# Attention in seven groups beside the message turns of a graph network, with destinations spread in a pass of their own

### Which function is being tuned?

```python
def _gcn_layer(x, src, dst, norm, W, b):
    h = x @ W
    agg = segment_sum(h[src] * norm[:, None], dst)
    return agg + b                        # with one self loop for each node

# second block, run on h = relu(layernorm(x)); sources and destinations are rows of h
h_src_t = log_map_zero(h)[src]
msg_t = sum over r of einsum('ei,hio->eho', where(etype == r, h_src_t, 0), rel_weight[r])
msg_h = exp_map_zero(msg_t)
diff_t = log_map_zero(mobius_add(h[src], -h[dst]))
score = leaky_relu(einsum('ed,ehd->eh', diff_t, attn_vec[etype]))
m = segment_max(score, dst)
ex = exp(score - m[dst])
alpha = ex / segment_sum(ex, dst)[dst]
lam = 2.0 / (1.0 - C * sum(msg_h * msg_h) + EPS)
w = alpha * lam
mid = project_to_ball(segment_sum(w * msg_h, dst) / (segment_sum(w, dst) + EPS))
h_new = exp_map_zero(mean over heads of log_map_zero(mid))

# the whole
h = relu(layernorm(x));  x = x + gcn(gcn(gcn(h)))      # relu after each layer
h = relu(layernorm(x));  x = x + h_new(h)
# x: 100000 x 64, 50000 edges sorted by destination, 8 edge types, 4 heads, all float32
```

### What was edited?

- Destinations: a pass of its own (`spread`) over all 49 chunks, ahead of everything else, with eight linked multiply-adds of 64 columns each instead of products, additions and a scan over 576 columns. Its rows go to DRAM as `hdst`. The row that crosses a partition's end is first written into the table by one scatter.
- Sources: gathered forwards, through a ring of four, stored to `hsrc`; 12 of the 49 chunks are stored within the spread pass, the others during the message turns. A message turn's scatter is issued behind the gathers ahead of it.
- Attention (`attention`): source and destination rows of a chunk are loaded side by side. The chunks are in seven groups (4, 6, 8, 8, 8, 8, 7). The first group is computed ahead of the first message turn, the chunks of every further one in the message turns of the group before it, one or two a turn. Then its scores, a maximum running on from the group before, and a factor by which the sums carried over are rescaled. In eight of the last turns the maxima cross the partitions.
- Masks: four products of 1024 columns a turn instead of eight of 512, with two instead of four PSUM banks for the sources.
- The layer that writes the table zeroes rows that own no node, by one more product of eight columns a chunk.

```diff
--- before.py
+++ after.py
+GROUPS = [4, 6, 8, 8, 8, 8, 7]
+assert sum(GROUPS) == NCH
+FIRSTS = [sum(GROUPS[:g]) for g in range(len(GROUPS))]
+FIRST = GROUPS[0]
+FROM = [C * t for t in FIRSTS]
...
+ATTS = {t: [] for t in range(NCH)}
+for g in range(1, len(GROUPS)):
+    turns = range(FIRSTS[g - 1], FIRSTS[g] - 1)
+    double = max(GROUPS[g] - len(turns), 0)
+    todo = list(range(FIRSTS[g], FIRSTS[g] + GROUPS[g]))
+    for i, t in enumerate(turns):
+        ATTS[t], todo = todo[0:2 if i < double else 1], todo[2 if i < double else 1:]
+    assert not todo
+
...
+AHEAD = 13
...
+            sp.wait_ge(s_inject, 16)
+            for k in range(4):
+                load_own(k)
+            for half in range(2):
+                load_masks(0, half)
+            for k in range(NCH):
+                sp.wait_ge(sa["chain"], k + 1)
+                if k >= 4:
+                    sp.wait_ge(s_spread[k % 4], 16 * (k // 4))
+                sp.dma_start(slots_at(hdst, NCH - 1 - k), spread_slot(k)).then_inc(s_spread[k % 4], 16)
+                if k + 4 < NCH:
+                    load_own(k + 4)
+                if k % 4 == 3:
+                    store_rows(k // 4)
+            for v in range(4):
+                sp.wait_ge(s_spread[v], 16 * ((NCH - 1 - v) // 4 + 1))
+            stored = NCH // 4
+            for k in range(2):
+                load_pair(k)
             for t in range(2):
                 load_sources(t)
-            for t in range(2):
                 load_x1(t)
-            load_masks(1, 0)
-            load_masks(1, 1)
+            for k in range(2, FIRST + 2):
+                load_pair(k)
+            for half in range(2):
+                load_masks(1, half)
...
+            def gather(k):
+                v = k % RING
+                pool.wait_ge(s_ring[v], (ringed(4, k) - 1) * (16 * C))
+                if k < RING:
                     pool.wait_ge(sl["chain"], 3 * NCH)
-                    return
-                pool.wait_ge(sa["used"], 2 * i + s - 1)
-                pool.wait_ge(sa["ps_t"], 2 * i + s - 1)
-                pool.wait_ge(s_hst[s], 16 * i)
-
-            for k in range(NCH):
-                i, s = k // 2, k % 2
-                if i > 0:
-                    pool.wait_ge(s_rows[s], i * (16 * C))
-                free(i, s)
+                else:
+                    pool.wait_ge(s_xst[v], row_stored(k - RING))
                 for c in range(C):
-                    j = (NCH - 1 - k) * C + c
-                    pool.indirect_dma_start(out=rows64[:, s, c, :], out_offset=None, in_=table[3][:, :],
+                    j = k * C + c
+                    pool.indirect_dma_start(out=rows64[:, v, c, :], out_offset=None, in_=table[3][:, :],
                                             in_offset=bass.IndirectOffsetOnAxis(ap=row_of_src[:, j:j + 1], axis=0)) \
-                        .then_inc(s_rows[s], 16)
-            for s in range(2):
-                pool.wait_ge(s_rows[s], used(1, 0, s) * (16 * C))
-
-            def scatter(i, s):
-                k = 2 * i + s
+                        .then_inc(s_ring[v], 16)
+
...
+            gather(0)
+            pool.wait_ge(sa["ready"], 1)
+            pool.indirect_dma_start(out=table[3][:, :],
+                                    out_offset=bass.IndirectOffsetOnAxis(ap=idx_inject[:, 0:1], axis=0),
+                                    in_=hclose[:], in_offset=None, bounds_check=last_node,
+                                    oob_is_err=False).then_inc(s_inject, 16)
+            gathered = 1
             for k in range(NCH - 3):
-                scatter(k // 2, k % 2)
+                while gathered < min(AHEAD + 2 * (k + 3), NCH):
+                    gather(gathered)
+                    gathered += 1
+                scatter(k)
...
+            def spread(k):
+
+                t, rows_ = NCH - 1 - k, spread_slot(k)
+                dve.wait_ge(s_own[k % 4], 16 * (k // 4 + 1))
+                if k > 0:
+                    dve.wait_ge(sa["chain"], k)
+                for c in reversed(range(C)):
+                    if k == 0 and c == C - 1:
+                        ins = V.tensor_copy(rows_[:, c, :], hnext[:])
+                    else:
+                        after = spread_slot(k - 1)[:, 0, :] if c == C - 1 else rows_[:, c + 1, :]
+                        ins = V.scalar_tensor_tensor(rows_[:, c, :], after, goes[:, t * C + c:t * C + c + 1], rows_[:, c, :],
+                                                     ALU.mult, ALU.add)
+                    if c > 0:
+                        link(ins)
+                ins.then_inc(sa["chain"], 1)
+
+            def attention(k):
+                g = group_of(k)
+                lo, mine = k * C, (k - FIRSTS[g]) * C
+                pair_ = pairbuf[:, k % 2, :, :]
+                dve.wait_ge(s_att[k % 2], att_loaded(k))
+                m = done(V.tensor_tensor(products, pair_[:, :, 0:D], pair_[:, :, D:2 * D], ALU.mult))
+                dve.wait_ge(sa["sq"], k + 1)
+                V.tensor_reduce(small[:, 0:2, lo:lo + C].rearrange("p a c -> p c a"),
+                                att_sq.rearrange("p c (a f) -> p c a f", f=D), AX.X, ALU.add)
+                done.wait(m)
+                V.tensor_reduce(small[:, 2, lo:lo + C], products, AX.X, ALU.add)
+                dve.wait_ge(sa["dots"], 2 * k + 2)
+                by_a = bank[3][:].rearrange("p (c a r h) -> p a c r h", a=2, r=R, h=H)
+                for a in range(2):
+                    m = done(V.tensor_tensor(dot_parts[:, a, :, :, :], by_a[:, a, :, :, :],
+                                             bc(onehot[:, k, :, :].rearrange("p r (c k) -> p c r k", k=1), [P, C, R, H]), ALU.mult))
+                done.wait(m)
+                for a in range(2):
+                    ins = V.tensor_reduce(dots_g[:, a, mine:mine + C, :], dot_parts[:, a, :, :, :].rearrange("p c r h -> p c h r"),
+                                          AX.X, ALU.add)
+                ins.then_inc(sa["used"], 1)
+
+            def differences(g):
+
+                lo, n = FROM[g], COLUMNS[g]
+                a2, b2, ab = (small[:, q, lo:lo + n] for q in range(3))
+                v4, v5, v6, v7 = (gv[q][:, 0:n] for q in range(4))
+                dve.wait_ge(sa["used"], FIRSTS[g] + GROUPS[g])
+                m = done(V.tensor_scalar(v4, ab, -2.0 * CURV, 1.0, ALU.mult, ALU.add))
+                link(V.tensor_tensor(v5, a2, b2, ALU.mult))
+                link(V.scalar_tensor_tensor(v5, v5, CURV ** 2, v4, ALU.mult, ALU.add))
...
+                V.tensor_scalar(v6, v6, 0.0, None, ALU.max).then_inc(sa["op"], 1)
+
+            def clips(g):
+                n = COLUMNS[g]
+                dve.wait_ge(sa["act"], 4 * g + 2)
+                V.tensor_scalar(fac_t[:, 0:2 * n], fac_t[:, 0:2 * n], 1.0 - 1e-5, None, ALU.min)
+                V.tensor_scalar(fac_r[:, 0:2 * n], fac_r[:, 0:2 * n], 1.0 / (1.0 - 1e-5), None, ALU.max).then_inc(sa["op"], 1)
+
+            def scores(g):
+                lo, n = FROM[g], COLUMNS[g]
+                dve.wait_ge(sa["act"], 4 * g + 3)
+                link(V.tensor_tensor(fac_l[:, 0:2 * n], fac_l[:, 0:2 * n], fac_t[:, 0:2 * n], ALU.subtract))
+                V.scalar_tensor_tensor(small[:, 3, lo:lo + n], fac_l[:, 0:n], 0.5, fac_r[:, 0:n], ALU.mult, ALU.mult)
+                link(V.scalar_tensor_tensor(gv[2][:, 0:n], fac_l[:, n:2 * n], 0.5, fac_r[:, n:2 * n], ALU.mult, ALU.mult))
...
+                link(V.tensor_tensor(score_g[:, 0:n, :], dots_g[:, 0, 0:n, :], dots_g[:, 1, 0:n, :], ALU.subtract))
+                link(V.scalar_tensor_tensor(score_g[:, 0:n, :], score_g[:, 0:n, :], 0.2, score_g[:, 0:n, :], ALU.mult, ALU.max))
+
+            def maxima(g):
+
+                lo, n = FROM[g], EDGES[g]
+                if g > 0:
+                    link(V.tensor_copy(before, max_g[:, COLUMNS[g - 1] - 1, :]))
+                for h in range(H):
+                    ins = V.tensor_tensor_scan(dots_g[:, 0, 0:n, h], starts[:, lo:lo + n], score_g[:, 0:n, h],
+                                               before[:, h:h + 1] if g > 0 else -BIG, ALU.add, ALU.max)
+                link(ins)
+                for h in range(H):
+                    ins = V.tensor_tensor_scan(max_g[:, 0:n, h][:, ::-1], stops[:, lo:lo + n][:, ::-1],
+                                               dots_g[:, 0, 0:n, h][:, ::-1], -BIG, ALU.add, ALU.max)
+                link(ins)
+                if g > 0:
+                    link(V.tensor_tensor(falls[:, 0:H], before, max_g[:, 0, :], ALU.subtract))
+                    V.tensor_scalar(falls[:, 0:H], falls[:, 0:H], 0.0, None, ALU.min)
+                V.tensor_tensor(score_g[:, 0:n, :], score_g[:, 0:n, :], max_g[:, 0:n, :], ALU.subtract).then_inc(sa["op"], 1)
+                link(V.tensor_tensor(dots_g[:, 1, 0:n, :], max_g[:, 0:n, :],
+                                     bc(headpen[:, lo:lo + n].rearrange("p (c k) -> p c k", k=1), [P, n, H]), ALU.add))
```

(172 more changed lines are left out.)

565 lines of the change are left out of this document (239 added, 326 removed).

### Where does the old version spend its time?

The page is one execution under the profiler, slowest core; times in us unless marked ns, Lnnn a source line. Parts: engine busy times, 40 slices in busy tenths (PEclk is TensorE's granted clock), DMA queues, the critical chain, the costliest instruction groups (busy, mean ns, idle before and its releaser), DMA issues. The chain is left out here.

```text
span 4037.7 us, 36569 instructions
## 1 busy us (share of the span) xinstructions
PE 2412.1 (60%) x9172; PEld 1587.9 (39%) x9172; DVE 3289.3 (81%) x6073; ACT 1615.3 (40%) x2906; POOL 2586.9 (64%) x2371
## 2 busy tenths in 40 slices
PE   8945626666546666443434455554777777777772
PEld 1212313333323333211111345453666666666562
DVE  8999937777669999666666678778899999999996
ACT  0028724444323333211112455552454444444453
POOL 7778877777667777377777577771245544445445
PEclk9979968888778998855555555555888888888886
DMA  2249948777679999644545323222445554545441
GB/s 56 52 148 349 338 128 259 257 254 252 222 256 325 332 325 330 232 148 146 152 146 152 88 74 79 75 77 53 110 129 133 134 133 125 135 129 139 126 130 57
DMA packets 432393, 684.74 MB, mean 170 GB/s; under 512 B 174772, under 2 KB 230674, under 8 KB 425946
## 3 DMA queue, kind: packets, MB, share of 16 engines
q1 hardware_dynamic: 275910, 324.04, 26.2%
q10 hardware_dynamic: 80900, 283.60, 19.3%
q0 software_dynamic: 75408, 75.12, 9.7%
HBM read 322.82 MB, written 362.42 MB: 170 GB/s over the span
## 5 line engine op out<-in xcount | busy, mean ns | idle before, releaser
L576 PE MATMUL banks<-relw,xm 128*128 128x256 f32 x3136 | 865.4, 441 | 292.3 <-DVE xm L653 291.9
L541 POOL DMA_INDIRECT out<-outs,idx_out x392 | 559.1, 1426 | 706.0 <-DVE outs L728 600.9
L1130 POOL DMA_INDIRECT rows<-table,row_of_src x784 | 806.6, 1029 | 282.5 <-issue 232.8
L576 PEld LDWEIGHTS banks<-relw,xm 128*128 128x128 f32 x3136 | 684.6, 222 | 459.1 <-DVE xm L653 343.2
L1130 POOL DMA_INDIRECT rows<-x_in,idx_dst x392 | 445.6, 1137 | 127.4 <-issue 119.2
L1383 DVE SCALAR_TENSOR_TENSOR score<-score,cont,rows 128x64 f32<-128x64 f32 x1170 | 334.3, 286 | 193.1 <-DMA rows<-table,row_of_src 156.3
L1130 POOL DMA_INDIRECT rows<-nodes,srci x392 | 389.9, 995 | 123.0 <-issue 118.0
L531 POOL DMA_INDIRECT rows<-table,row_of_src x392 | 377.6, 963 | 140.8 <-issue 112.4
L1755 PE MATMUL banks<-ident,zbuf 128*128 128x128 f32 x588 | 133.5, 368 | 528.9 <-DVE zbuf L1405 528.9
L1620 ACT COPY dots<-banks 128x512 f32<-128x512 f32 x147 | 86.1, 586 | 654.3 <-PE banks L1755 654.3
L1755 PEld LDWEIGHTS banks<-ident,zbuf 128*128 128x128 f32 x588 | 87.9, 184 | 596.0 <-DVE zbuf L1405 596.0
(11 more groups left out here) (310 smaller groups left out, 5461.9 us busy)
## 6 DMA issues: line engine op xcount, KB each, us to landing
table<-outs ACTq DMA_DIRECT2D x144, 512.0 KB, 2.8
hidden<-hT ACTq DMA_DIRECT2D x98, 512.0 KB, 5.4
xd<-hidden ACTq DMA_DIRECT2D x98, 512.0 KB, 5.3
masks<-relrows SPq DMA_DIRECT2D x196, 256.0 KB, 4.4
layer_sums<-score SPq DMA_DIRECT2D x147, 256.0 KB, 4.8
table<-outs SPq DMA_DIRECT2D x147, 256.0 KB
selfr<-table SPq DMA_DIRECT2D x147, 256.0 KB, 2.9
msums<-xd SPq DMA_DIRECT2D x25, 1056.0 KB, 5.4
```

The costliest lines, as they stand in the source:

```text
L541: pool.indirect_dma_start(out=out[:, :], out_offset=bass.IndirectOffsetOnAxis(ap=idx_out[:, k * C + c:k * C + c + 1], axis=0), in_=o1[:, s ...
L576: ins = nc.tensor.matmul(bank[4 + c // 2][:, 256 * (c % 2):256 * (c % 2) + 256], xm[:, c, q * P:(q + 1) * P], relw[:, q, :], start=(q == 0 ...
L1130: pool.indirect_dma_start(out=ring[:, v, c, :], out_offset=None, in_=table_[:, :], in_offset=bass.IndirectOffsetOnAxis(ap=array[:, j:j + 1 ...
```

### What were the times without the change?

| | |
|---|---|
| median of 3 runs | 4042.43 us (4036.42 to 4045.44) |
| profiled execution, own time | 4039.44 us |
| its span in the trace | 4037.7 us |
| VectorE (DVE) busy | 3289.3 us, 81% |
| GpSimd (POOL) busy | 2586.9 us, 64% |
| TensorE (PE) busy | 2412.1 us, 60% |
| ScalarE (ACT) busy | 1615.3 us, 40% |
| message stage, 3200 to 3600 us: busy of 400 us | DVE 382.35, PE 307.79, ACT 194.35, POOL 192.75; granted clock 0.84 |
| score stage, 2500 to 2600 us: busy of 100 us | DVE 78.24, POOL 74.51, PE 55.17, ACT 54.65; granted clock 0.50 |
| line 775, last VectorE instruction of a message turn, x49 | starts from 2849.1 to 4000.8 us |
| line 828, once in each score chunk, x49 | starts from 2258.0 to 2748.3 us |
| POOL gathers of the score stage, line 531, x392 | median 944 ns, starts from 2244.9 to 2745.8 us |
| mask products in the message stage, line 653, 128x512 | 681 ns each, 8 a turn |

### What happened to the run time?

The kernel now needs 2.3% less time.

The kernel after takes 3949.51 us (median of 4 runs, 3943.86 to 3951.57), the kernel before, in the same comparison, 4042.39 us. The ratio is 0.977, 95% interval 0.9753 to 0.9787: faster by 93 us. The profiled execution has a span of 3948.2 us against 4037.7 us.

What follows compares the result with a forecast made beforehand. VectorE, over 95% busy, was taken to bound the message turns, with VectorE and gathers both near their limit in the score stage; 4042 - 385 ahead of the messages + 300 in them = 3957, about 3960 us, range 3895 to 4045.

Steps and rivals of the forecast that it cites:

- both near their limit: Score stage before: a chunk takes 10.2 us, with VectorE and the gathers both claimed close to their limit.
- way to slower: Message turns: TensorE and ScalarE hold VectorE up, a chunk costs 10 us, not 4.6; adds 243 us, 4200 us; slower 0.11.
- The spread pass: Ahead of the messages: 49 x 8 multiply-adds of 286 ns and a little for the link, 127 us.
- The four chunks: Ahead of the messages: four attention chunks one after the other through TensorE at half clock, 9 us each, 36 us.
- The start: Ahead of the messages: injecting the row and loading, about 10 us.
- The rest: Ahead of the messages: the first group's scores and masks, some 20 us, and waits, 10 us.
- One chunk in a turn: Message turns: each of 45 attention chunks costs VectorE 4.6 us with overlap, 207 us in all.
- A second chunk in a turn: In nine message turns a second chunk waits for ScalarE and TensorE behind the first, about 4 us each, 35 us.
- Six groups: Message turns: six groups of scores and maxima, mostly narrow instructions of about 0.2 us, 12 us each, 72 us.
- The crossing: Message turns: the maxima crossing the partitions takes 12 us.
- wider masks: Message turns: the wider mask products give back 15 us.
- waits at the end of a turn: Message turns: 20 us of VectorE's waits for ScalarE at the end of turns are filled.

### Why was the prediction right?

The forecast was 3960 us, 385 us less ahead of the messages and 300 us more in them. The measured time is 3949.5 us, with 377 us less and 297 us more.

**The main cause.** Before, the attention of 49 chunks and its scores were a stage of their own of 591 us, and for all but its last 85 us, the block that makes the scores, GpSimd's gathers set the pace. In the score chunks of the kernel before, 2260 to 2740 us, GpSimd's gathers and VectorE's longest wait read (group by line; who waited for whom):

```profile
L531 POOL DMA_INDIRECT rows<-table,row_of_src x376 | 361.2, 961 | 119.7 <-issue 107.8 <-DMA hsrc<-rows 11.9
DVE agghead L828 <- DMA rows<-table,row_of_src: 60.7, 47, 3.6
```

Busy time and the short gaps between the gathers add up to all of the 480 us, one gather every 1.28 us and 10.2 us for the eight of a chunk, while VectorE was busy 78% of the time (TensorE and ScalarE 55%, from 2500 to 2600 us) and waited for the rows. The forecast had both near their limit; the gathers were at it, VectorE was not. Now 214 us are left ahead of the first message turn: the destinations, four chunks and the first group. The gathers of the other chunks and the work of 45 chunks went into the message turns. There VectorE sets the pace, busy 96% of the time before (3200 to 3600 us), so the work moved there is paid for at VectorE's own length, 297 us. The difference is 79 us, and with 10 us in the layers it makes the 89.5 us between the spans.

What keeps the price that low is that TensorE's and ScalarE's parts of a chunk run beside the message work: when they were made to wait until VectorE came to the attention, a turn with one chunk took 32.6 us instead of 27.2, VectorE waited 4.2 us for TensorE at each of 45 chunks, and the kernel took 4121.9 us, 172 us more and 85 us more than before the change. The forecast's way to slower, in which the other engines hold VectorE up at every chunk, had 243 us for this.

**The stage ahead.** The spread pass was put at 127 us from the 286 ns of a multiply-add and took 130.3 us. The four chunks were put at 36 us and took 36.5 us (9.1 us each, one after the other through TensorE at a granted clock of 0.50). The start was put at 10 us and took 17.4 us, 13.2 us of it a wait for the rows behind the injected one. The rest was put at 30 us together and took about 30 us.

**One chunk in a turn.** Put at 4.6 us; measured 4.13 us, 27.20 less 23.07 us, the latter from turns without attention. The forecast added up five kinds of VectorE instruction and said that their overlap was counted, but 0.69 + 0.69 + 1.22 + 0.84 + 1.20 is 4.64 us with nothing taken off. No wait stands between them, as forecast; the starts overlap by about 0.1 us each, and that is the missing 0.5 us.

**A second chunk in a turn.** Put at 4.6 and some 4 us of waiting; it costs about 10.4 us (37.6 less 27.2 us). The timeline of the kernel after shows why, in turn 1 (start, length, engine, line, operation; DMA issues and other work left out):

```profile
2500.28 1.11 DVE L873 TENSOR_REDUCE smax<-h 128x32 f32<-128x256 f32 x2
2501.31 0.68 DVE L860 TENSOR_TENSOR agghead<-wide 128x512 f32<-128x512 f32 x1
...
2501.48 1.06 ACT L612 ACTIVATE outs<-wide 128x1024 f32<-128x1024 f32 x1 [10.58 <-DVE smax L873]
...
2502.57 1.22 DVE L862 TENSOR_REDUCE small<-outs 128x16 f32<-128x1024 f32 x1 [0.58 <-ACT outs L612]
...
2503.06 1.97 PE L633 MATMUL banks<-avblk,lnc 128*128 128x64 f32 x8 [8.48 <-ACT lnc L616]
...
2509.07 1.00 PE L633 MATMUL banks<-avblk,lnc 128*128 128x64 f32 x8
...
2510.11 0.75 DVE L869 TENSOR_TENSOR h<-banks,onehot 128x256 f32<-128x256 f32 x2 [5.73 <-PE banks L633]
```

VectorE begins the second chunk at 2501.31, but ScalarE may square its rows only when the first chunk has given the buffer back (2501.48), TensorE's products share one bank, and between them stand eight message products and a copy; the last dot products come at 2509.07 and VectorE goes on at 2510.11, 5.7 us late. The 45 chunks together: 36 x 4.13 + 9 x 10.4 = 242 us, and the forecast had 207 + 35 = 242. That these agree is luck, as two errors of size cancelled: the first chunk was 0.5 us too dear in the forecast, in 36 turns, and the second 1.8 us too cheap, in nine.

**Groups and crossing.** Six groups were put at 12 us each, and the turns with a group and no chunk are 10.6 to 11.8 us longer than 23.07, 68 us in all. The rescaling is 0.64 us a group. The crossing was put at 12 us and took 9.7 us in four turns.

**Masks and waits.** 35 us were put back for wider masks (15) and for waits at the end of a turn (20). A turn without attention did become 0.75 us shorter, 23.82 to 23.07, 36 us over the stage. But the masks are only a small part: with narrow masks put back alone a turn took 27.34 instead of 27.20 us, 7 us in all, half of the 15. A wait of VectorE for ScalarE at the end of a turn, some 0.36 us in most turns, is gone, as forecast. From the waits of the message stage before:

```profile
DVE score L775 <- ACT prod L639: 23.3, 47, 2.2
```

What the remaining 0.2 to 0.3 us a turn are is not isolated.

**What the forecast left out.** It had no term for GpSimd in the message turns. In turns 14 to 16 VectorE waits 14.7 us in all because GpSimd, with two gathered chunks and a scatter each turn in about 33 us, had fallen behind, the queue of stores waited for its gathers, and masks and sources stood behind the stores. With the gathers two chunks further ahead of the scatters, the stores of the turns left as they were and chunks 12 to 15 stored ahead of the first turn, these waits went away and the kernel took 3934.2 us against 3951.1 us of the same kernel without the lead, on the same chip; 14 of these 17 us are read in the three turns. With the stores moved four chunks earlier together with the gathers nothing was gained (3956.2 us). And with the attention left out of the turns the kernel took 3805.3 us, 144 us less, where 257 us would have gone if VectorE alone set the pace: turns 6 to 18 stayed at 30 to 35 us. So the message stage after is bound by VectorE first and by GpSimd close behind, up to the last gathered chunk.

**The layers.** They end 10 us earlier in the trace after, though one small product a chunk was added. Seven traces with the same layers differ by 8 us at this point, and the latest lies 2 us ahead of the one trace of before. So these 10 us may be mostly the spread of the runs; whether some of it belongs to the change stays open.

**The gain in VectorE's terms.** Outside the layers VectorE is busy 73 us less (1577.1 to 1504.2 us) and idle 6 us less (217.9 to 211.5 us). So the change did not fill VectorE better over the whole: the 58 us of idle time that went ahead of the first turn came back as 52 us in the turns; without the other engines' parts beside the message work it would have been some 170 us more. The change gave VectorE less to do. Most of that is the destinations: products, additions, a scan over 576 columns and a copy, 3.7 us a chunk and 181 us in all, against eight multiply-adds, 2.3 us a chunk. The scan alone before, 2243 to 2833.4 us, and the multiply-adds after, 2232.6 to 2446.6 us (groups by line):

```profile
L816 DVE TENSOR_TENSOR_SCAN prod<-prod 128x576 f32<-128x576 f32 x49 | 66.9, 1365 | 1.7
L849 DVE SCALAR_TENSOR_TENSOR xm<-xm,goes 128x64 f32<-128x64 f32 x391 | 112.3, 287 | 17.8 <-DMA xm<-table 0.6
```

The wider masks take 21 us off the busy time, of which the run with narrow masks gives 7 us as time. In the score stage before, where the gathers set the pace, less work for VectorE on the destinations would hardly have shown; in the new order it does. That is an argument from the traces and not shown by a run: the cheaper forms were not tried alone in the kernel before.

The Trainium skill, page "Perfetto Trace Analysis", section "Optimization Strategy", says that where the most-contended engine changes over time, interleaving the regimes may help. This case agrees: GpSimd's gathers set the pace of the score stage (10.2 us a chunk) and VectorE that of the message stage (busy 96%).

### What carries over to other kernels?

Before moving a stage into the turns of another, find what sets the pace of each. An engine that is 75% busy can be the one, if short gaps between its instructions fill the rest, as with the gathers here. Price the stage that moves at the bounding engine's own instruction lengths, and check that every other engine's part can start a piece earlier; where a second piece in the same turn shares the first one's buffers, price it as serial (10.4 us here, against 4.1). Then count the engine that is second, here GpSimd's gathers and scatters, over the turns that hold the most of its work, and look at what else stands in a queue that waits for it. A queue that stores gathered rows and also loads the next operands hands every late gather on to the engine that needs the operands.

### What did the runs show of the hardware?

- Of two products of 512 columns (682 ns each) against one of 1024 (1215 ns), the sum of the lengths says 149 ns saved, but back to back they cost 1.19 against 1.13 us: the starts of instructions that don't wait for each other overlap. The Trainium skill, page "VectorE: DVE Perf Modes", section "The TRN2 errata — SBUF-src ops pay a fixed extra latency per instruction", gives (N+151)/0.96 ns for a float32 addition of two tensors of N columns. The lengths of the products of two tensors in SBUF agree with it in this trace (692 ns at 512, 1225 at 1024, 2281 at 2048), but a saving worked out from that fixed part would be an estimate of 157 ns for each pair, 0.63 us a turn, and the run with narrow masks measured 0.14 us a turn.
- GpSimd issues an indirect DMA every 1.25 us (944 ns and 300 ns), and stood still for 63.4 us with a ring of four full.
- The granted clock was 0.50 through the score stage before (2243 to 2760 us), with TensorE busy for 55 of 100 us (2500 to 2600 us), and 0.50 after from 2232 to 2424 us, where TensorE was all but idle up to the four chunks. It was 1.00 from 2435 to 2447 us, with TensorE busy for 11.5 of 12 us, and 0.84 before and 0.82 after in the message turns.
